# Attention as one list of slots, with the maximum pass 22 steps ahead in the last layer

**Trace summary.** How to read it: one execution, slowest core, us unless ns; L and a number is a source line. 1 busy time by engine, 2 the same in 40 slices (tenths; PEclk the granted TensorE clock), 3 DMA queues, 4 the chain that set the end, 5 groups by cost and what they waited for, 6 DMA issues and landing times.

```text
span 1988.9 us, 34831 instructions
## 1 busy us (share of the span) xinstructions
PE 1679.6 (84%) x12756; PEld 760.0 (38%) x12756; DVE 1385.7 (70%) x3656; ACT 1079.7 (54%) x1493; POOL 294.4 (15%) x330
## 2 busy tenths in 40 slices
PE   4762967969789999986589899999999999999798
PEld 3762934837522323222222222232322232323455
DVE  4544446365489999912769998999999999981322
ACT  2321411313257777786211777777777777778542
POOL 2134033044320200000201231320202010000000
PEclk9885966958789999999655999999999999999899
DMA  7111231212401010000202020202020202001000
GB/s 276 57 54 35 64 73 49 60 28 60 97 3 27 18 33 13 1 2 1 43 1 43 2 44 2 41 5 44 2 44 2 44 2 44 2 2 37 1 0 22
DMA packets 144582, 68.29 MB, mean 34 GB/s; under 512 B 107568, under 2 KB 140336, under 8 KB 143008
## 3 DMA queue, kind: packets, MB, share of 16 engines
q1 hardware_dynamic: 139808, 55.64, 12.1%
q0 software_dynamic: 4608, 10.43, 1.7%
HBM read 25.09 MB, written 15.40 MB: 20 GB/s over the span
## 4 chain that ended last, share of the span: by engine, by line
PE 62%; DVE 21%; issue 5%; ACT 4%; POOL 4%; DMA 2%; DVEq 0%; POOLq 0%; ACTq 0%
PE oacc L676 18%; PE sq L662 12%; DVE mpart L1154 9%; PE st L901 6%; PE sq L911 5%; DVE consts L1150 4%; PE st L637 4%; PE misc L662 4%; PE st L807 3%; POOL xs_dram L536 3%; ACT xT L984 3%; DVE masked L1150 2%; PE sq L817 1%; PE st L755 1%; POOL xn L544 1%
## 5 line engine op out<-in xcount | busy, mean ns | idle before, releaser
L1154 DVE TENSOR_REDUCE mpart<-sq 128x1 f32<-128x512 f32 x876 | 569.7, 683 | 69.6 <-PE sq L662 54.8
L984 ACT ACTIVATE big<-st 128x1024 f32<-128x1024 f32 x480 | 430.4, 897 | 331.7 <-PE st L644 190.3
L662 PE MATMUL sq<-big 64*128 64x512 bf16 (+3 forms) x1404 | 490.5, 386 | 70.6 <-DVE mpart L1154 41.7
L676 PE MATMUL oacc<-big 128*32 128x512 f32 (+3 forms) x1920 | 446.7, 544 | 7.1 <-issue 5.7
L676 PE MATMUL oacc<-xT,big 128*32 128x512 f32 (+3 forms) x1920 | 446.7, 544 | 0.0
L984 ACT ACTIVATE xT<-st 128x1024 f32<-128x1024 f32 x480 | 428.5, 893 | 0.3
L637 PE MATMUL st<-big 64*128 64x512 bf16 (+3 forms) x1920 | 386.3, 351 | 24.3 <-ACT xT L984 16.4
L662 PEld LDWEIGHTS sq<-big 64*128 64x128 bf16 x1404 | 119.9, 94 | 522.1 <-DVE mpart L1154 387.4
L1150 DVE CUSTOM_DVE_ANT_0 consts<-sq,mask_row 128x128 bf16<-128x128 f32 (+3 forms) x528 | 239.2, 478 | 29.6 <-PE sq L662 16.0
L662 PE MATMUL misc<-big 64*128 64x512 bf16 (+3 forms) x516 | 198.1, 384 | 44.1 <-DVE mpart L1150 15.5
L1154 DVE TENSOR_REDUCE mpart<-misc 128x1 f32<-128x512 f32 x276 | 188.3, 682 | 6.1 <-PE sq L662 5.4
(11 more groups left out here) (200 smaller groups left out, 1740.5 us busy)
## 6 DMA issues: line engine op xcount, KB each, us to landing
big<-in_w SPq DMA_DIRECT2D x8, 1024.0 KB, 13.8
y<-xs_dram SPq DMA_DIRECT2D x28, 256.0 KB, 3.1
ys_dram<-big SPq DMA_DIRECT2D x28, 256.0 KB, 2.4
big<-big SPq DMA_DIRECT2D x192, 2.0 KB
xs_dram<-big POOLq DMA_DIRECT2D x1, 1984.0 KB, 13.5
big<-in_moe_w SPq DMA_DIRECT2D x1, 1728.0 KB, 6.9
big<-big SPq DMA_TRANSPOSE x96, 3.2
x<-in_x SPq DMA_DIRECT2D x1, 1024.0 KB, 5.4
```

Source lines behind the costliest of these rows:

```text
L662: pe.matmul(o[:, 0:n], qT[gpar][rows, t, h // 2, :], kT[gpar][rows, 4 * kc:4 * kc + n // P, h // 2, :], start=True, stop=True).then_inc(sq ...
L676: m = pe.matmul(oacc[32 * h:32 * h + 32, off:512], vpad[gpar][:, j, h, :], probs[s % 2][h // 2][:, h % 2, off:512], start=(j == 0), stop=( ...
L984: act.activation(probs[s % 2][a_][:, :, off:512], st[a_][:, :, off:512], ACT.Exp)\
L1154: dve.tensor_reduce(m, unit[:, 0:n], AX.X, ALU.max).then_inc(max_done, 1)
```

**Timings so far.**

| what | us |
|---|---|
| median of 3 runs (1988.72 to 1994.06) | 1991.47 |
| profiled execution, its own time | 1990.66 |
| its span | 1988.9 |
| TensorE matmul (PE) busy | 1679.6 (84%) |
| VectorE (DVE) busy | 1385.7 (70%) |
| ScalarE (ACT) busy | 1079.7 (54%) |
| GpSimd (POOL) busy | 294.4 (15%) |

**Computes.**

```
x = L0_attn_x
xn = _layernorm(x)
x = x + _L0_attn_ref(xn, ...) + _L0_ffn_ref(xn, ...)      # 16 heads; 4 layers of 16 experts
xn = _layernorm(x)
x = x + _L1_attn_ref(xn, ...) + _L1_ffn_ref(xn, ...)      # one shared k, v head; 16 heads, then 4 experts
...
scores = jnp.einsum('bhtd,bhsd->bhts', q, k) / jnp.sqrt(jnp.float32(D))
scores = jnp.where(causal, -jnp.inf, scores)
y = jnp.einsum('bhts,bhsd->bhtd', jax.nn.softmax(scores, axis=-1), v)
```

**Patch.** Both layers' steps become one list of slots, each with an output step and a maximum step, either of which may be missing. The maximum pass leads by 40 steps in the first layer, as before, and by 22 in the second, across the borders of groups. The dense products of the other attention (`hT1`, `qkv1`) are put in the first 14 slots of the second layer, two `qkv1` tiles a slot. Turning the maxima and outputs (which uses the third PSUM bank, `misc`) has its slots from the same list, and with them the slots in which the maximum pass may not use that bank. ScalarE's copy of a finished chunk comes between the two exponentials of the next step instead of after both.

```diff
+LEAD0, LEAD1 = 40, 22
+def slots_of(first, last, lead):
+    seq = [(g, s) for g in range(first, last + 1) for s in range(NSTEP)]
+    return [(seq[i - lead] if i >= lead else None, seq[i] if i < len(seq) else None)
+            for i in range(len(seq) + lead)] + [(None, None)] * 3
+SLOTS = slots_of(0, GL - 1, LEAD0)
+L1_AT = len(SLOTS)
+SLOTS += slots_of(GL, 3 * GL - 1, LEAD1)
...
+MAX_AT = {M_AT[g, CHUNK_END[c]] + 1: (g, c) for g, c in ENDS}
+OUT_AT = {S_AT[g, CHUNK_END[c]]: (g, c) for g, c in ENDS}
...
+MISC_SLOTS = {*MAX_AT, *(i + 2 for i in OUT_AT)}
-        _clear = (_s not in MISC_STEPS or _h <= 1) and (_s - 1 not in MISC_STEPS or _h >= 4)
+        _clear = (_i not in MISC_SLOTS or _h <= 1) and _i - 1 not in MISC_SLOTS
...
-UNIT_AT = {**{2 + n: ("hT1", n) for n in range(4)}, **{8 + n: ("qkv1", n) for n in range(NT)}}
+UNITS_AT = {**{L1_AT + 1 + n: [("hT1", n)] for n in range(4)},
+            **{L1_AT + 7 + n: [("qkv1", 2 * n), ("qkv1", 2 * n + 1)] for n in range(NT // 2)}}
...
+            for i in range(lo, hi):
+                S, M = SLOTS[i]
+                ahead = SLOTS[i + 1][0] if i + 1 < NSLOT else None
+                if M:
+                    scores(*M, 0)
                 for a_ in range(2):
+                    if ahead:
+                        if i + 1 == L1_AT + LEAD1 and a_ == 0:
+                            pe.wait_ge(freed["qkv1"], NT)
+                        scores_t(*ahead, a_)
+                    if M:
+                        scores(*M, 1 + a_)
+                if S:
+                    weigh(*S)
+                if M:
+                    scores(*M, 3)
...
-            def exp(g, s):
+            def exp(g, s, ended):
                 c, j = STEPS[s]
                 off = 128 * max(0, j - 4 * c)
                 for a_ in range(2):
+                    if a_ == 1 and ended:
+                        read_out(*ended)
                     act.wait_ge(st_done, 2 * NSTEP * g + (2 * s + a_ + 1))
```

More of the change, by code:

```diff
@@ new lines @@
+SLOTS = slots_of(0, GL - 1, LEAD0)
+L1_AT = len(SLOTS)
+SLOTS += slots_of(GL, 3 * GL - 1, LEAD1)
+NSLOT = len(SLOTS)
+S_AT = {w: i for i, (w, _) in enumerate(SLOTS) if w}
+M_AT = {w: i for i, (_, w) in enumerate(SLOTS) if w}
+ENDS = [(g, c) for g in range(3 * GL) for c in range(NCH)]
+MAX_AT = {M_AT[g, CHUNK_END[c]] + 1: (g, c) for g, c in ENDS}
+OUT_AT = {S_AT[g, CHUNK_END[c]]: (g, c) for g, c in ENDS}
+TURN_AT = {S_AT[g - 2, CHUNK_START[-1] + 4 * c + 3]: (g, c) for g, c in ENDS if g in (2, 3) or g >= GL + 2}
@@ L66 @@
+TURN_AT.update({L1_AT + 10 + c: (GL + 1, c) for c in range(NCH)})
 SPARE = 2
+MISC_SLOTS = {*MAX_AT, *(i + 2 for i in OUT_AT)}
 UNIT_BANK, UNIT_BEFORE = [], []
-_last = {0: -2, 1: -1, SPARE: None}
-for _s in range(NSTEP):
-    for _h in range(HG):
-        _clear = (_s not in MISC_STEPS or _h <= 1) and (_s - 1 not in MISC_STEPS or _h >= 4)
-        _b = min((b for b in _last if _clear or b != SPARE), key=lambda b: -HG * NSTEP if _last[b] is None else _last[b])
+_last = {0: -1, 1: -1, SPARE: -1}
@@ L73 @@
+for _i, (_, _m) in enumerate(SLOTS):
+    for _h in range(HG if _m else 0):
+        _clear = (_i not in MISC_SLOTS or _h <= 1) and _i - 1 not in MISC_SLOTS
+        _b = min((b for b in _last if _clear or b != SPARE), key=lambda b: _last[b])
         UNIT_BANK.append(_b)
         UNIT_BEFORE.append(_last[_b])
[L75 to L79, removed]
+        _last[_b] = len(UNIT_BANK) - 1
 WINDOWS = {(1, "gather"): (0, 8), (2, "scatter"): (8, 16), (2, "gather"): (16, 24),
-           (3, "scatter"): (24, 32), (3, "gather"): (32, NSTEP)}
@@ L88 @@
-UNIT_AT = {**{2 + n: ("hT1", n) for n in range(4)}, **{8 + n: ("qkv1", n) for n in range(NT)}}
-PROJECT_AT = {**{3 + n: ("yTa", n) for n in range(4)}, **{9 + n: ("proja", n) for n in range(4)}}
-NORM_AT = 14
+           (3, "scatter"): (24, 32), (3, "gather"): (32, LEAD0)}
+UNITS_AT = {**{L1_AT + 1 + n: [("hT1", n)] for n in range(4)},
+            **{L1_AT + 7 + n: [("qkv1", 2 * n), ("qkv1", 2 * n + 1)] for n in range(NT // 2)}}
+PROJECT_AT = {**{M_AT[3 * GL - 1, NSTEP - 1] + 2 + n: ("yTa", n) for n in range(4)},
+              **{M_AT[3 * GL - 1, NSTEP - 1] + 8 + n: ("proja", n) for n in range(4)}}
@@ L95 @@
+NORM_AT = {S_AT[GL + n, 14]: n for n in range(2)}
 NORM_TILES = (1, 4, 6, 10, 13)
@@ L118, with __init__ @@
 class Steps:
-    def __init__(self, eng, sem, passed=None):
-        self.eng, self.sem, self.n, self.loop, self.passed = eng, sem, 0, 0, passed
+    def __init__(self, eng, sem):
+        self.eng, self.sem, self.n = eng, sem, 0
     def __call__(self, ins):
@@ L130, in sync @@
     def sync(self):
-        need(self.eng, self.sem, self.n + self.loop)
-        if self.passed is not None and not isinstance(self.loop, int):
-            self.eng.sem_inc(self.passed, 1)
+        need(self.eng, self.sem, self.n)
 def build(nc, a, out):
@@ L267, in build @@
         dve_step = sem("dve_step")
-        pool_step, pool_passed = sem("pool_step"), sem("pool_passed")
+        pool_step = sem("pool_step")
         consts_cast = sem("consts_cast")
@@ L312, in tok, with kqv_at @@
             return slice(tile * P, tile * P + P)
+        def kqv_at(g):
+            return g + GL if g < GL else g - GL
         def group(i, slot_):
-            if isinstance(slot_, int):
-                return kqv[:, slot_, i, :, :].rearrange("p t (h d) -> p t h d", d=D)
-            return kqv[:, bass.ds(slot_, 1), i, :, :].rearrange("p a t (h d) -> p (a t) h d", d=D)
+            return kqv[:, slot_, i, :, :].rearrange("p t (h d) -> p t h d", d=D)
         def mqa_part(i, g):
@@ L325, in mqa_part @@
             return group(i, g), mqa_rows[:, :, lo:lo + D].unsqueeze(2).to_broadcast([P, NT, HG, D])
[L327 to L394, removed]
@@ L396, in nxt, with fill, fill_quarter @@
-        def nxt(ga, par, gb):
-            return gb % 2 if ga is None else 1 - par
-        def fill(emit, eng, l, move):
+        def fill(attention, eng, l, move):
             if (l, move) in WINDOWS:
-                emit(eng, None, None, 0, None, 0, -GL, WINDOWS[l, move])
-        def fill_quarter(emit, eng, l, q):
+                attention(eng, *WINDOWS[l, move])
+        def fill_quarter(attention, eng, l, q):
             if (l, "gather") in WINDOWS:
@@ L409, in fill_quarter, with turn, turn_all, sp_attention @@
                 at_ = [lo + (hi - lo) * i // 4 for i in range(5)]
-                emit(eng, None, None, 0, None, 0, -GL, (at_[q], at_[q + 1]))
-        def max_to(sp, g, par, c):
+                attention(eng, at_[q], at_[q + 1])
+        def turn(sp, g, c):
+            for dst, src in ((kT, ktok), (qT, qtok)):
+                sp.dma_start_transpose(dst[g % 2][:, 4 * c:4 * c + 4, :, :].rearrange("p t a k -> p (t a) k"),
+                                       src[:, 4 * c:4 * c + 4, :, :].rearrange("p t h r -> p (t h r)"))\
+                  .then_inc(turned[c], 16)
+        def turn_all(sp, g):
+            sp.wait_ge(qk_packed, g + 1)
+            for c in range(NCH):
+                turn(sp, g, c)
+        def sp_attention(sp, lo, hi):
+            for i in range(lo, hi):
+                if i in MAX_AT:
+                    max_to(sp, *MAX_AT[i])
+                if i in TURN_AT:
+                    g, c = TURN_AT[i]
+                    if c == 0:
+                        sp.wait_ge(qk_packed, g + 1)
+                    if g % GL > 1 or g >= 2 * GL:
+                        sp.wait_ge(st_done, 2 * NSTEP * (g - 2) + 2 * (CHUNK_START[-1] + 4 * c + 4))
+                    turn(sp, g, c)
+        def max_to(sp, g, c):
             sp.wait_ge(mT_read, 4 * g + c + 1)
@@ L415, in max_to @@
                 row = 64 * (h % 2) + MROW
-                sp.dma_start(qT[par][row:row + 2, 4 * c:4 * c + 4, h // 2, :],
+                sp.dma_start(qT[g % 2][row:row + 2, 4 * c:4 * c + 4, h // 2, :],
                              mT[c % 2][2 * h:2 * h + 2, :].rearrange("e (t k) -> e t k", k=P))\
@@ L465, in _ @@
                           .then_inc(ys_stored[q % 2], 16)
+                if l == 1:
+                    sp.wait_ge(pads_set, 1)
+                    turn_all(sp, 0)
                 fill(sp_attention, sp, l, "gather")
[L467 to L470, removed]
+            sp.wait_ge(down_done, NS * LAYERS)
+            turn_all(sp, 1)
+            sp_attention(sp, LEAD0, L1_AT)
+            sp.wait_ge(st_done, 2 * NSTEP * GL)
+            turn_all(sp, GL)
+            sp_attention(sp, L1_AT, NSLOT)
             for c in range(NCH):
@@ L477, in _, with pack @@
             sp.wait_ge(out_done, 16)
-        def pack(eng, steps, g, slot_, which):
+        def pack(eng, steps, slot_, which):
             for i in range(3):
@@ L496, in pack_part, with pool_qk @@
                 steps.sync()
-        def pool_qk(pool, steps, g, slot_):
+        def pool_qk(pool, steps, g):
             for c in range(NCH):
@@ L502, in pool_qk, with pool_v @@
             steps.sync()
-            pack(pool, steps, g, slot_, "K")
```

(212 more changed lines are left out.)

8 lines of the change are left out of this document (1 added, 7 removed).

**Estimate beforehand.** It took the second layer's middle stage as nearly full on VectorE and TensorE (651 and 653 of 698 us). Savings of 38 and 35 us against 45 gave about -28, the copy cost some 5: 1968 us, range 1945 to 1988.

**After the run.** Change in run time: +0.83%.

The changed kernel takes 2007.21 us (median of 4 runs, 2006.21 to 2008.27) against 1990.93 us before, in a ratio of 1.0083 with a 95% interval of 1.0067 to 1.0099: slower by about 16 us. The profiled execution has a span of 2004.4 us.

A forecast was written before the change was run, and what follows sets the result against it.

The forecast's parts named there:

- The copy: At chunk ends, the moved copy waits for the weighing before: 0 to 0.5 us at each of 48, some 5 us lost.
- The lead: Second layer, 22 steps instead of 40: 38 us gone at the start, 35 at the tail, 45 added; about -28 us.
- 0.05 us longer or shorter: Shifted pairing of wide and narrow steps moves a mixed step by this much either way: 15 us over 298 steps.
- The tail: Output steps alone at the second layer's end: 22 of 40 steps stay, 42 of 77 us, so 35 us gone.
- The start: Second layer's output pass starts at about 1044 instead of 1082, after the last dense product at 1044.32: 38 us gone.
- The strongest way named to the slower side: Maximum steps lose the third PSUM bank more often; mixed step 2.62 us, costing 39 us, kernel near 2002 us; slower 0.06.

**Why the prediction was wrong.**

**The main cause.** The kernel got slower because ScalarE's copy of a finished chunk now stands between the two exponentials of the next step. ScalarE took its work in the order of the program: the copy waits for TensorE to end the chunk's last weighing, and the second exponential, which needs nothing of that, waits behind it. It starts 1.85 us after the first instead of 0.92, and the next chunk's first weighing starts 2.59 us after the last one of the chunk before, instead of 1.84. With the copy alone put back behind both exponentials, and the lead of 22 steps kept, the kernel took 1981.72 us, a ratio of 0.9955 to the kernel before, against 1.0083 with the copy in between: the copy's place costs 25 us.

Ratios to the kernel before, with the list of slots in all four:

| | lead of 40 | lead of 22 |
|---|---|---|
| copy behind both exponentials | 1.0028 | 0.9955 |
| copy between them | 1.0076 | 1.0083 |

The forecast was 23 us faster, the outcome 16 us slower. Of the 39 us between them the copy makes 20 (25 instead of 5), the lead 13 (15 won instead of 28) and the list of slots 6 (instead of nothing).

**The copy: right way, wrong size.** It was forecast that the copy would hold up the exponential, at 0 to 0.5 us for each of 48 chunk ends, "some 5 us in all". This is the term that was mis-sized, by a factor of five: at three of four chunk ends in a group of the second layer it is 0.66 to 0.74 us, more than the upper bound, and 25 us in all. It was sized from a chunk's end at a lead of 40, where the next step's first exponential starts only 0.5 us ahead of the chunk's last weighing. With a lead of 22 it starts 0.94 us ahead, so the copy stands waiting for 0.34 us with the second exponential behind it. At a lead of 40 the copy's place costs some 10 us.

**The lead: half of what was forecast.** 28 us were forecast; with the copy behind both exponentials in both, a lead of 22 against a lead of 40 gave 1.0028 - 0.9955 = 0.73%, some 15 us. The forecast allowed for a mixed step (an output step and a maximum step in one slot) 0.05 us longer or shorter, and it became 2.59 instead of 2.54 us, 13 us over 298 steps. Part of that is the turns of maxima and outputs through the third PSUM bank, which mostly stand alone with a lead of 22: a lone turn costs 0.91 us, shown by a run in which it was moved, and 0.67 us beside another one. Whether the rest is wide maximum steps beside narrow output steps was not tried.

**The tail: right. The start: right in number, by luck.** It was forecast that the output steps alone would shrink to 42 us, and they took 43. The output pass was to start at about 1044 us, behind a last dense product left where it was, and it started at 1042, but not for that reason. The last dense product started 48 instead of 79 us into the layer: its 32 matmuls took 559 ns each instead of 927 on average, and the granted clock from the layer's first score product to its first weighing was 0.68 instead of 0.50. The output pass then waited for the 22 maximum steps, in a layer that had begun 10 us later.

**The list of slots itself: not priced.** With lead and copy both as before, the list alone has a ratio of 1.0028, some 6 us: a mixed step took 2.54 instead of 2.49 us, 14 us over 280 steps. That was partly made up by the dense work, two products a slot: from the layer's first score product to its first weighing it took 107 us instead of 121. The turns of a group's last chunk moved to the next group's first two slots. That this move is the reason for the longer step was not tried apart.

Taken in this order the parts give +0.28% for the list, -0.73% for the lead and +1.28% for the copy, +0.83% in all; they add up because each is a difference of two of the runs. They do not stand alone: with the copy between the exponentials the lead gains nothing (1.0083 against 1.0076). The strongest way named to the slower side, a mixed step of 2.62 us by the loss of the third bank, came close in number (2.65 us). Of the growth of 0.16 us the copy makes 0.06, the list 0.05 and the lead 0.04, so that too was in part luck.

The Trainium skill, Perfetto Trace Analysis, section Identifying Performance Opportunities, says that where the most-contended engine changes over time, interleaving those regimes may help. The runs agree, at 0.73% for the lead, as long as the copy stands behind both exponentials. The same section of the Trainium skill says that a gap that keeps coming back can mean that there is not enough SBUF or PSUM for the next tile. The trace fits that, without proving it: a step with a turn in the third PSUM bank takes 3.40 us, and 2.49 with the turn moved away, but 0.59 us of it are the turn's own transposes.

**What to carry to other kernels.**

An engine that takes its work in the order of the program, as ScalarE did here, should not be given work that waits for another engine ahead of work that is ready. Before moving an operation forward, look at whether it waits where it will stand, in the new schedule and not only in the old, and whether what stands behind it is on the chain of waits. And when a change has several parts, price each by a run of its own, and together: here the lead won 15 us with the copy in its old place and nothing with it in the new one.

**What the runs showed of the hardware.**

A tiny VectorE subtraction of two tensors in SBUF (L1044, 128x16) took 1.07 us instead of 0.18 while GpSimd was packing the next group. VectorE's timeline of the changed kernel, in two groups with GpSimd packing and in a later one without:

```profile
1374.75 1.08 DVE L1044 TENSOR_TENSOR mtok<-negm,mtok 128x16 bf16<-128x16 f32 x1
...
1478.40 1.07 DVE L1044 TENSOR_TENSOR mtok<-negm,mtok 128x16 bf16<-128x16 f32 x1
...
1687.40 0.18 DVE L1044 TENSOR_TENSOR mtok<-negm,mtok 128x16 bf16<-128x16 f32 x1
```

```profile
1478.28 1.16 POOL L462 TENSOR_TENSOR big<-big 128x512 f32<-128x512 f32 x1
```

The slow one at 1478.40 ends at 1479.47, when GpSimd's own operation, in the second fence, ends (1479.44). The Trainium skill, GPSIMD Engine Reference, section Specifications, says that the two engines share SBUF interfaces, with contention for VectorE instructions with two SBUF inputs; the trace agrees, with these numbers. The subtraction stands on the way of the maxima back into the queries, and TensorE waits with them. By windows of the changed kernel, a pair for each of the three groups:

```profile
1374.00:1378.00 4.00, 2.63 (x32) 1.32 (x31) 3.86 (x10) 0.66 (x2) 3.79 (x7) 1.00 0.00 0
1378.00:1384.00 6.00, 5.11 (x40) 1.49 (x38) 5.35 (x10) 5.03 (x7) 4.35 (x6) 1.00 0.02 4
...
1478.00:1482.00 4.00, 2.55 (x32) 1.24 (x31) 3.90 (x9) 0.90 (x3) 3.71 (x7) 1.00 0.00 0
1482.00:1488.00 6.00, 5.76 (x31) 1.12 (x29) 4.82 (x8) 4.71 (x6) 4.07 (x5) 0.54 0.01 1
...
1687.00:1691.00 4.00, 3.34 (x36) 1.44 (x34) 3.89 (x10) 1.57 (x4) 0.00 (x0) 1.00 0.00 0
1691.00:1697.00 6.00, 4.47 (x36) 1.19 (x33) 5.35 (x10) 5.26 (x7) 0.00 (x0) 1.00 0.02 4
```

In the group at 1478 TensorE was busy 2.55 of 4 us, and in the next 6 us the granted clock was 0.54, near the lower of its two levels (1.2 GHz); in the group without packing it was busy 3.34 of 4 us and stayed at 1.00 (2.4 GHz). But one group earlier, at 1374, the subtraction took as long, TensorE was busy 2.63 of 4 us, and the clock stayed at 1.00. So that the slow subtraction made the clock fall is not shown.
